# Two attention layers on eight cores: the five products ahead of the first chunk taken out

## What was changed

The five products and the memset and the semaphore that they needed are gone. In the table of ring buffers, 0 and 2 change places for the units Q0, Q1, O1, O0, D1, D2 and Qa; the step that frees ring 0 (the last pass of the second chunk) is now waited for by Q1 instead of Q0. All other orders are as they were.

```diff
 RING_OF = {
-    "C0": 0, "C1": 0, "C2": 1, "C3": 1, "Q0": 0, "Q1": 2, "V0": 3, "V1": 4, "O1": 2, "KV1": 1, "O0": 0, "U0": 5, "U1": 3,
-    "D0": 4, "D1": 2, "D3": 1, "D2": 0, "D4": 5, "D7": 3, "D5": 4, "Qa": 2, "D6": 5, "Qb": 1, "Oa": 3, "Ob": 5,
+    "C0": 0, "C1": 0, "C2": 1, "C3": 1, "Q0": 2, "Q1": 0, "V0": 3, "V1": 4, "O1": 0, "KV1": 1, "O0": 2, "U0": 5, "U1": 3,
+    "D0": 4, "D1": 0, "D3": 1, "D2": 2, "D4": 5, "D7": 3, "D5": 4, "Qa": 0, "D6": 5, "Qb": 1, "Oa": 3, "Ob": 5,
 }
 FREED_BY = {
-    "Q0": ("key pass", 1, 2), "O1": ("Q0", 0), "KV1": ("K0", 3), "O0": ("query pass", 0, 2), "U1": ("value half", 1, 1),
+    "Q1": ("key pass", 1, 2), "O1": ("Q0", 0), "KV1": ("K0", 3), "O0": ("query pass", 0, 2), "U1": ("value half", 1, 1),
...
-WAKING = 5
...
-                dve.memset(pr[:, 0, 0:N], 0.0).then_inc(warm, 1)
                 inputs_lo(0)
...
             def _(pe):
-                def waking():
-                    pe.wait_ge(warm, 1)
-                    for _ in range(WAKING):
-                        pe.matmul(bank(("K0", 0))[:, 0:N], pr[:, 0, 0:P], pr[:, 0, 0:N])
-
...
-                waking()
                 key_pass(0, 0)
```

More of the change, by code:

```diff
@@ L318, in build_program @@
                     "dve_rest": dve_rest, "pool_rest": pool_rest}
-        warm, zeroed, key_mask_ready = map(sem, ("warm", "zeroed", "key_mask_ready"))
+        zeroed, key_mask_ready = map(sem, ("zeroed", "key_mask_ready"))
         resid0_ready, resid_mlp_ready, resid1_ready = map(sem, ("resid0_ready", "resid_mlp_ready", "resid1_ready"))
```

## The computation

```python
# layer 0: latents x (16,128,512) attend to [context, latents]
h = concat([ctx, x], axis=1)
q = x @ q_w + q_b                       # 16 heads of 32
k, v = split(h @ kv_w + kv_b)           # 256 keys an entry
a = softmax(where(mask, q @ k.T / 32, -inf)) @ v
r = rmsnorm(a @ out_w + out_b + x) * w
x1 = gelu(r @ w1 + b1) @ w2 + b2 + x    # 512 -> 2048 -> 512
# layer 1: grouped-query attention of x1 to ctx, 32 heads of 16, 8 KV heads
o = softmax(q1 @ k1.T / 4 + mask) @ v1
out = layernorm(o @ Wo + bo + x1) * gamma + beta
```

## Where the time went without the edit

| | before |
|---|---|
| time, median of 3 runs | 167.03 us (166.78 to 167.31) |
| profiled execution: time / span of the slowest core | 166.49 us / 164.5 us |
| cores 0, 1, 6, 7: span, mean granted clock | 163.6 to 164.5 us, 0.820 to 0.825 |
| cores 2, 3, 4, 5: span, mean granted clock | 149.1 to 152.0 us, 0.993 to 1.000 |
| TensorE busy on core 6 (matmul) | 154.3 us, 94% |
| chain that ended last: PE / DVE / DMA | 87% / 5% / 3% |

### One profiled run, no edit

The page is one execution under the profiler, slowest core; times in us unless marked ns, Lnnn a source line. Parts: engine busy times, 40 slices in busy tenths (PEclk is TensorE's granted clock), DMA queues, the critical chain, the costliest instruction groups (busy, mean ns, idle before and its releaser), DMA issues.

```text
span 164.5 us, 3344 instructions; the slowest of 8 cores (149.1 to 164.5 us)
## 1 busy us (share of the span) xinstructions
PE 154.3 (94%) x1109; PEld 130.1 (79%) x1109; DVE 105.8 (64%) x335; ACT 91.9 (56%) x238; POOL 57.2 (35%) x72
## 2 busy tenths in 40 slices
PE   7799999999999999899999999999998987999980
PEld 5578997788788878799998899988885855678570
DVE  0366629978855836598547535572416989997674
ACT  3045754988995643857426501411247989998510
POOL 3141747419384422600005013000000869775411
PEclk9998888888888888888888888888888888888885
DMA  4899999300603034249992254910000000000011
GB/s 119 252 330 322 334 326 294 122 6 14 225 16 126 6 132 146 109 135 248 298 301 71 107 158 144 289 78 0 2 4 0 0 0 6 0 0 4 0 64 64
DMA packets 6495, 19.94 MB, mean 121 GB/s; under 512 B 720, under 2 KB 1360, under 8 KB 6480
## 3 DMA queue, kind: packets, MB, share of 16 engines
q1 hardware_dynamic: 6480, 19.74, 38.1%
HBM read 19.22 MB, written 0.52 MB: 120 GB/s over the span
## 4 chain that ended last, share of the span: by engine, by line
PE 87%; DVE 5%; DMA 3%; issue 2%; POOL 1%; ACT 0%; POOLq 0%; DVEq 0%; SPq 0%
PE bank L1586 16%; PE bank L1599 15%; PE bank L1454 9%; PE bank L1545 8%; PE bank L1414 8%; PE bank L1365 6%; PE bank L1441 5%; PE bank L1619 4%; PE bank L1488 3%; PE bank L1481 3%; DMA raw<-units 3%; PE bank L1392 3%; DVE pr L1022 2%; PE bank L1556 2%; PE bank L1402 1%
## 5 line engine op out<-in xcount | busy, mean ns | idle before, releaser
L734 ACT ACTIVATE pr<-pr,nmax 128x256 f32<-128x256 f32 (+1 forms) x64 | 28.3, 449 | 3.9 <-DVE nmax L1022 3.9
L1022 DVE CUSTOM_DVE_ANT_0 pr<-bank,madd 128x128 f32<-128x128 f32 (+1 forms) x96 | 26.2, 329 | 3.2 <-PE bank L1454 1.6
L1454 PE MATMUL bank<-columns_sb,pr 128*128 128x128 f32 x128 | 20.2, 308 | 0.9 <-ACT pr L734 0.7
L1454 PEld LDWEIGHTS bank<-columns_sb,pr 128*128 128x128 f32 x128 | 16.9, 155 | 3.7 <-ACT pr L734 1.0
L637 POOL TENSOR_TENSOR pr<-pr,nmax 128x512 f32<-128x512 f32 x8 | 8.3, 1042 | 27.8 <-DVE nmax L1022 27.8
L820 ACT ACTIVATE pr<-bank,columns_sb 128x256 f32<-128x256 f32 x16 | 7.3, 469 | 18.4 <-PE bank L1586 15.6
L1586 PE MATMUL bank<-QThi,between 128*128 128x256 f32 x80 | 16.7, 305 | 0.0
L1586 PEld LDWEIGHTS bank<-QThi,between 128*128 128x128 f32 x80 | 14.5, 221 | 0.1
L756 ACT ACTIVATE pT<-bank 128x512 f32<-128x512 f32 x21 | 12.0, 599 | 2.8 <-PE bank L1454 2.6
L734 ACT ACTIVATION_READ_ACCUMULATOR pr<-pr,nmax 128x1 f32 x64 | 12.4, 194 | 0.0
L1586 PE MATMUL bank<-QTlo,between 128*128 128x256 f32 x40 | 12.2, 305 | 0.0
(11 more groups left out here) (262 smaller groups left out, 443.3 us busy)
## 6 DMA issues: line engine op xcount, KB each, us to landing
raw<-units SPq DMA_DIRECT2D x30, 512.0 KB, 6.2
late_rows<-rows SPq DMA_DIRECT2D x1, 768.0 KB, 6.9
raw<-units SPq DMA_DIRECT2D x2, 256.0 KB, 3.7
bv_row<-rows SPq DMA_DIRECT2D x2, 256.0 KB, 6.1
x_rows_sb<-x_rows SPq DMA_DIRECT2D x1, 512.0 KB, 8.6
bo_row<-rows SPq DMA_DIRECT2D x1, 256.0 KB, 8.7
w_row<-rows SPq DMA_DIRECT2D x1, 256.0 KB, 8.9
b_row<-rows SPq DMA_DIRECT2D x1, 256.0 KB, 9.8
```

The lines of the kernel that those rows point to most:

```text
L734: last = act.activation(part, part, ACT.Exp, bias=least, scale=-1.0, accum_out=den[:, n, at:at + 1])
L1022: last = dve.tensor_tensor_reduce(pr[:, PR_OF[(n, j)], cols], bank(("S", n, j))[:, cols], madd[:, entry(n), :], -scale, FAR, ALU.add, ALU. ...
L1454: mm = pe.transpose(bank(("P", n, j))[:, i * P:(i + 1) * P], pr[:, PR_OF[(n, j)], i * P:(i + 1) * P], ident)
```

## Timing with the edit

The kernel now needs 7.5% less time.

| | before | after |
|---|---|---|
| time, median of 4 runs | 167.00 us (166.78 to 167.31) | 167.78 us (155.01 to 168.22) |
| ratio to the kernel before, 95% interval | | 0.9247 [0.9174, 0.932] |
| profiled execution: time / span of the slowest core | 166.49 / 164.5 us | 155.01 / 153.0 us |
| TensorE busy on the profiled core | 154.3 us, 94% | 136.1 us, 89% |
| all executions that list their cores: time | | 154.03, 155.01, 166.66, 167.59, 167.98, 168.22 us |

The time after has two levels, and the median hides it: two of six executions took 154 to 155 us, four took 166.7 to 168.2 us. The ratio leaves out the executions in which one die was slower than the other: of the kernel after that leaves the two at the low level, while an execution of the kernel before with a throttled pair on each die, as the profiled one, counts.

A forecast was written before the change was run, and what follows sets the result against it. TensorE was taken as the bound from the first chunk on. Cold passes cost 2.3 us, less 0.26 us of swallowed waiting and some 0.4 us of later throttle: 167.0 + 1.6 = 168.6 us, range 167.1 to 169.9 us.

The forecast's parts named there:

- that the throttle comes anyway: TensorE's clock: the throttle to 0.81, at 11 to 12 us in the profile, comes without the waking too, perhaps later.
- 0.4 us back: Start of dense work: the throttle may come later by as much as that work, at 0.19 of the delay; some 0.4 us off.
- the rival that it named: Throttle sets in some 12 us later without waking, 12 x 0.19 = 2.3 us, ending at 166.4 us; faster by over 0.3%: 0.08.
- The cold start: TensorE's first passes without waking: two and a half at the low clock, 2.5 x 0.94 = 2.3 us lost.
- a swallowed wait: TensorE's wait after the first chunk's three passes: 0.26 us that the lateness swallows, taken off the loss.
- what is lost at the start is lost at the end: TensorE from the first chunk on: nearly no gaps, so lost time reaches the end, less a few waits under a microsecond.
- The exchanged rings at zero: Query weights around the second chunk's last pass: swapped ring buffers only move which ones wait for it; put at zero.

## Afterwards

### Why the prediction was wrong

**The cause.** The kernel falls from 167 to between 154 and 155 us in the executions in which no pair of cores is throttled: a throttled pair runs TensorE at 0.81 of its clock to the end and takes 164 to 166 us a core, an unthrottled one 149 to 153 us. The five waking products (the zero products ahead of the first chunk) raised the odds of a throttled pair. The kernel before had one in all 17 executions on one chip (62 of 68 pairs); with the products alone taken out, on the same chip, four of eight executions had none (4 of 32 pairs) and took 154.2 to 155.3 us. With the ring buffers alone exchanged, the ratio to the kernel before was 0.9989 [0.9972, 1.0007]. How much the products raise the odds depends on the chip: on two others the kernel before had 30 of 44 and 14 of 44 pairs throttled, the last near the 7 of 24 of the kernel after, and the kernel without the products didn't run there. And where a pair was throttled, in four of its six executions, the kernel after took 166.7 to 168.2 us, no gain at all.

**The step that failed: that the throttle comes anyway.** The prediction took the fall of the clock to 0.81 at 11 to 12 us as given and asked only how much later it would come (0.4 us back, or 2.3 us in the rival that it named). What the runs showed in its place is that without the products it often doesn't come: two of six executions of the kernel after had all eight cores at 0.996 to 1.000, at 154.0 and 155.0 us. The profile before held the sign: four cores with the same work had a clock of 0.99 to 1.00 and ended 12 to 15 us earlier, in whole pairs (2 and 3, 4 and 5). Whatever decides between 0.82 and 1.00 is worth 12 us in a kernel whose TensorE is 94% busy, and it is decided early, where the change acts. The rival had the right place and direction, but let the throttle come later instead of not at all; its sum was off too, as 167.0 + 2.3 - 0.26 - 2.3 gives 166.7 and not 166.4 us.

In the profiles the clock fell to 0.81 for good, on 18 of the 20 throttled cores 4.3 to 7.5 us behind the first real pass; on the other two, behind fourteen waking products on numbers other than zero, it fell at 8.5 and 8.7 us, about when the first real pass began (9.01 and 8.58 us). By the Trainium skill ("TensorE: Matmul & The Clock Gate", section "Seeing it yourself") a peak-current limiter takes a whole die to 13/16 of the clock, within about 5 to 20 us of a third core of that die starting dense products, and all-zero operands don't trip it. The 0.81 agrees, and so, roughly, does the delay; no run here multiplies zeros alone. That it comes for a whole die and whenever three cores are busy is not what was measured: here pairs fell singly, and in many executions none did with all eight cores busy.

**The cold start was sized nearly rightly at the start, but little of it arrives at the end.** The prediction had 2.0 us for two and a half passes at 1.2 GHz less a swallowed wait, and took it that what is lost at the start is lost at the end. In the profile after, all three passes were at 1.2 GHz, and core 6 needed 5.28 us instead of 2.91 us for the first chunk, 2.4 us more. But the kernel before was not free of cold passes: in its profile the first one took 1.8 to 2.1 us on four of eight cores, against 1.2 to 1.3 us on the others. Over the eight cores of a profile the first chunk took 3.3 us on average with the five products and exchanged rings and 4.95 us without the products, on the same chip, 1.7 us more. At the end, over all executions on that chip, a throttled core took 164.3 us before and 164.8 us without the products, an unthrottled one 150.5 and 151.2 us: 0.5 and 0.7 us more. The time of throttled executions hardly moved at all, from a median of 166.8 to 166.9 us, where the prediction had 1.6 us more. A part may be the throttle that comes later: the throttled cores had a mean clock of 0.827 instead of 0.822, and 0.005 x 165 / 0.82 = 1.0 us, an estimate, more than twice the 0.4 us allowed for. Where the rest goes was not found. That most executions of the kernel after, at 166.7 to 168.2 us, came close to the predicted 168.6 us confirms nothing of the step that failed.

**The exchanged rings at zero** was right as far as it was tested, with the waking kept; without the waking the two ring tables ran only on different chips.

**What makes the waking bring the throttle is not settled.** Low clock in the first real passes isn't needed to escape: with fourteen waking products on zeros these passes ran at 2.4 GHz, and nine of twelve executions had no throttled pair (4 of 48 pairs). Waking that doesn't lift the clock did no harm: with two products 0 of 24 pairs. Two explanations stay, and the runs speak against either in part. The first is the step out of a short pause at 2.4 GHz into real products. Eleven products and then a wait for the second chunk's weights gave a throttled pair in seven of seven executions, fourteen products without the wait on the same chip in one of six; but in the profile with the wait the three cores that stood still for 0.7 us or more were not throttled, and the throttled pair stood still for 0.05 us. And eight products, with nearly no pause, still had a throttled pair in six of six (11 of 24 pairs). The second is how late real products run at 2.4 GHz: from 5.3 us on, on most cores, behind five products, from 6.2 to 7.5 us behind eight products, from 8.6 to 9.3 us behind eleven and the wait, from 8.8 to 10.1 us behind fourteen, and from about 9 to 12 us behind two or none. The shares of throttled pairs fall roughly in that order (32 to 91%, 46%, 36%, 8%, 0 to 29%), but over several chips, and on the one chip that ran both, eleven and the wait had 36% and the kernel before 32%, though 3 us apart. Fourteen products on numbers other than zero had a throttled pair in seven of eight executions, so the draw of the waking itself may add. Not tried: another length of the pause with the number of products and the start of the real ones kept, and two kernels of this kind on one chip often enough to tell 45% from 70%.

### What to carry to other kernels

When cores with equal work differ in granted clock in one and the same execution, the throttle may be a matter of chance, and the first question to a change is what it does to that chance; count throttled cores over many executions before trusting a median, a ratio or one profile. A waking of TensorE that saves 1.7 us at the start can cost 12 us if it makes the throttle near certain: compare it with none, with a short one and with one that runs into the real work without a pause.

### What was not expected of the hardware

- The clock falls for pairs of cores, not for single cores or whole dies: in all the profiles and lists of clocks the means of cores 0 and 1, 2 and 3, 4 and 5, 6 and 7 agree within 0.009. In the profiles it fell 4.3 to 7.5 us behind the first real pass on 18 of 20 throttled cores, and on the unthrottled ones not at all up to 130 us; a few pairs had a mean in between (0.954, 0.964, 0.896), so a late or passing throttle may exist.
- Once down it stayed at 0.81 for the rest of the profiled executions, about 150 us, while DMA traffic fell from some 300 GB/s to under 20 GB/s.
- Chips differ: the same kernel before had 91%, 68% and 32% of its pairs throttled on three of them, and on the third two of eleven executions took 153.3 and 153.7 us with no change at all.
